# Opening of a cross-attention and FFN kernel: load order, place of the gate's treatment, and the engine that normalises the first two rows

## What was changed

The first two rows (0 and 1) are normalised by VectorE instead of GpSimd. Row 0's normalisation stands between the splits of k's and q's weights. Row 1's statistics, variance and normalisation move from the body of row -2 to the body of row -1 on VectorE, and its inverse standard deviation on GpSimd moves behind the rope sums of k. The loads of ctx, k's weight and x for row 0 are issued ahead of the six constants, in that order. On ScalarE the gate's tanh moves behind the rounding of k's weight, and on VectorE its product with the output bias moves behind the split of q's weight; VectorE's own wait for the constants is gone (the later stage of the stream waits for them through the gate).

```diff
--- before.py
+++ after.py
@@ -226,10 +226,11 @@
 
         @block.sync
         def _(sp):
-            for dst, src in ((identity, ident), (cos_sb, cos), (sin_sb, sin), (causal_sb, causal)):
-                sp.dma_start(dst[:], src).then_inc(consts_loaded, 16)
-            sp.dma_start(gate[:, :], g_xattn.to_broadcast([P, 1])).then_inc(consts_loaded, 16)
-            sp.dma_start(gate_bo[:, :], bo.to_broadcast([P, D])).then_inc(consts_loaded, 16)
+            def load_consts():
+                for dst, src in ((identity, ident), (cos_sb, cos), (sin_sb, sin), (causal_sb, causal)):
+                    sp.dma_start(dst[:], src).then_inc(consts_loaded, 16)
+                sp.dma_start(gate[:, :], g_xattn.to_broadcast([P, 1])).then_inc(consts_loaded, 16)
+                sp.dma_start(gate_bo[:, :], bo.to_broadcast([P, D])).then_inc(consts_loaded, 16)
 
             def load_weight(n):
                 if n >= 2:
@@ -294,9 +295,10 @@
                 store_x2(b + -1)
                 load_ctx(b + 3)
 
+            load_ctx(Batch(0))
             load_weight(0)
-            load_ctx(Batch(0))
             load_x(Batch(0))
+            load_consts()
             load_weight(1)
             load_weight(2)
             load_weight(3)
@@ -363,10 +365,13 @@
                                             ALU.subtract).then_inc(out_split, 1)
 
             def body(b):
-                for t in range(TT):
-                    normalise(b + 2, t)
+                if b.row >= 0:
+                    for t in range(TT):
+                        normalise(b + 2, t)
                 rope("k", b + 1, 0)
                 rope("k", b + 1, 1)
+                if b.row == -1:
+                    inverse_std(b + 2)
                 split_out(b + -1, 2)
                 rope("q", b + 1, 0)
                 split_out(b + -1, 3)
@@ -375,7 +380,8 @@
                 if not (b + 2).is_first:
                     split_ctx(b + 2)
                 split_out(b, 0)
-                inverse_std(b + 3)
+                if b.row > -2:
+                    inverse_std(b + 3)
                 split_out(b, 1)
 
             split_ctx(Batch(0))
@@ -387,8 +393,9 @@
 
         @block.scalar
         def _(act):
-            act.wait_ge(consts_loaded, 16 * CONSTS)
-            nc.scalar.activation(gate[:, :], gate[:, :], ACT.Tanh).then_inc(gate_ready, 1)
+            def gate_tanh():
+                act.wait_ge(consts_loaded, 16 * CONSTS)
+                nc.scalar.activation(gate[:, :], gate[:, :], ACT.Tanh).then_inc(gate_ready, 1)
 
             def round_weight(n):
                 name = list(weights)[n]
@@ -485,6 +492,7 @@
                         round_out(b, (s - 12) // 2)
 
             round_weight(0)
+            gate_tanh()
             round_weight(1)
             body(Batch(-2))
             round_weight(2)
@@ -495,8 +503,16 @@
 
         @block.vector
         def _(dve):
-            dve.wait_ge(gate_ready, 1)
-            nc.vector.tensor_scalar(gate_bo[:, :], gate_bo[:, :], gate[:, 0:1], None, ALU.mult).then_inc(gate_bo_ready, 2)
+            def scale_bo():
+                dve.wait_ge(gate_ready, 1)
+                nc.vector.tensor_scalar(gate_bo[:, :], gate_bo[:, :], gate[:, 0:1], None, ALU.mult).then_inc(gate_bo_ready, 2)
+
+            def normalise(b):
+
+                dve.wait_ge(rstd_ready, b.count(1, 1))
+                for t in range(TT):
+                    nc.vector.tensor_scalar(x_raw[:, t, :], x_raw[:, t, :], moments[:, t, 0:1], rstd[:, t:t + 1],
+                                            ALU.subtract, ALU.mult).then_inc(xn_ready, 1)
 
             def split_weight(n):
                 name = list(weights)[n]
@@ -640,21 +656,29 @@
                         round_ctx(b + 2)
                     if s in (11, 12):
                         add_residual(b + -1, s - 11)
-                        statistics(b + 3, s - 11)
-                    if s == 13:
+                        if b.row > -2:
+                            statistics(b + 3, s - 11)
+                    if s == 13 and b.row > -2:
                         variance(b + 3)
+                    if b.row == -1 and s == 0:
+                        for t in range(TT):
+                            statistics(b + 2, t)
+                        variance(b + 2)
+                    if b.row == -1 and s == 4:
+                        normalise(b + 2)
                     if s == 15:
                         rope_cos("k", b + 2, 0)
                         rope_sine("k", b + 2, 0)
 
-            dve.wait_ge(consts_loaded, 16 * CONSTS)
             first = Batch(0)
             round_ctx(first)
             for t in range(TT):
                 statistics(first, t)
             variance(first)
             split_weight(0)
+            normalise(first)
             split_weight(1)
+            scale_bo()
             body(Batch(-2))
             split_weight(2)
             body(Batch(-1))
```

## What the kernel has to compute

```python
def _layernorm(x, axis=-1, eps=1e-05):
    m = jnp.mean(x, axis=axis, keepdims=True)
    v = jnp.var(x, axis=axis, keepdims=True)
    return (x - m) / jnp.sqrt(v + eps)
...
    q = (Q @ Wq.T).reshape(b, s, N_HEADS, HEAD_DIM)
    k = (K @ Wk.T).reshape(b, s, N_HEADS, HEAD_DIM)
    v = (V @ Wv.T).reshape(b, s, N_HEADS, HEAD_DIM)
    q = apply_rope(q)
    k = apply_rope(k)
    # scores, padding and causal mask, softmax, product with v
    return out @ Wo.T + bo
...
x = x + jnp.tanh(g_xattn[0]) * _L0_xattn_ref(_layernorm(x, axis=-1), ctx_1024, ctx_1024, mask, Wq, Wk, Wv, Wo, bo)
x = x + jnp.tanh(g_ffn[0]) * _L0_ffn_ref(_layernorm(x, axis=-1), w_gate, w_up, w_down)
```

## The kernel as it stood

| quantity | value |
|---|---|
| time, median of 3 runs | 2413.91 us (2413.74 to 2414.47) |
| time of the profiled execution | 2415.12 us |
| its span | 2413.3 us |
| mean granted TensorE clock | 0.989 of full speed |
| busy share of the span, TensorE matmul | 97% |
| VectorE | 60% |
| ScalarE | 48% |
| GpSimd | 35% |
| DMA, data queue | 45.8% of 16 engines |

### Its profile

One profiled execution on the slowest core, in us unless ns is written; L12 is line 12 of the kernel. 1 busy time (PEld: TensorE's weight loads), 2 busy tenths in 40 slices (PEclk: granted clock), 3 DMA queues, 4 the chain that ended last, 5 costly groups with the idle time before them and its releaser, 6 DMA issues. The chain is left out here.

```text
span 2413.3 us, 51274 instructions
## 1 busy us (share of the span) xinstructions
PE 2331.2 (97%) x17786; PEld 2098.7 (87%) x17786; DVE 1448.3 (60%) x4629; ACT 1159.4 (48%) x3819; POOL 851.0 (35%) x838
## 2 busy tenths in 40 slices
PE   4999999999999999999968999999999999999999
PEld 4888888888888888888748999999999999999998
DVE  3667767776776666666635555555555555555554
ACT  2666666666676676666746222222222222222222
POOL 5766767767667667677410000000000000000000
PEclk9999999999999999999969999999999999999999
DMA  5887788888888888887833000000000000000100
GB/s 158 146 155 146 140 156 141 146 156 142 149 152 142 151 149 138 156 140 146 126 97 111 36 36 27 27 36 36 18 36 36 34 20 36 36 27 27 36 36 18
DMA packets 97411, 223.52 MB, mean 93 GB/s; under 512 B 16512, under 2 KB 21120, under 8 KB 96640
## 3 DMA queue, kind: packets, MB, share of 16 engines
q1 hardware_dynamic: 97152, 220.20, 45.8%
HBM read 85.92 MB, written 33.55 MB: 50 GB/s over the span
## 5 line engine op out<-in xcount | busy, mean ns | idle before, releaser
L961 ACT ACTIVATE th<-gu_ps 128x256 f32<-128x256 f32 x384 | 147.8, 385 | 772.5 <-PE gu_ps L1138 772.5
L1138 PE MATMUL gu_ps<-ffn_xt_hi,ffn_hi 128*128 128x256 f32 x3072 | 499.5, 284 | 7.6 <-issue 5.3
L1138 PE MATMUL gu_ps<-ffn_xt_lo,ffn_hi 128*128 128x256 f32 x3072 | 492.9, 283 | 0.0
L1138 PEld LDWEIGHTS gu_ps<-ffn_xt_hi,ffn_hi 128*128 128x128 f32 x3072 | 443.6, 190 | 37.9 <-issue 8.3
L1052 DVE SCALAR_TENSOR_TENSOR silu<-th,gu_ps 128x256 f32<-128x256 f32 x384 | 161.7, 421 | 499.3 <-ACT th L961 499.2
L408 ACT ACTIVATE prob<-prob,neg_max 128x128 f32<-128x128 f32 (+1 forms) x1024 | 452.2, 445 | 18.7 <-DVE neg_max L578 18.4
L1138 PEld LDWEIGHTS gu_ps<-ffn_xt_lo,ffn_hi 128*128 128x128 f32 x3072 | 423.4, 191 | 0.0
L941 POOL TENSOR_TENSOR ffn_rstd<-ffn_var_eps,ffn_minus_half 128x2 f32<-128x2 f32 x32 | 22.1, 690 | 1088.8 <-DVE ffn_var_eps L1034 1088.8
L423 ACT ACTIVATE probt<-probt_ps 128x384 f32<-128x384 f32 x384 | 188.5, 491 | 350.7 <-PE probt_ps L767 348.5
L578 DVE CUSTOM_DVE_ANT_0 prob<-score_ps,mask_sb 128x128 f32<-128x128 f32 (+1 forms) x1024 | 319.2, 348 | 16.9 <-PE score_ps L752 15.9
L1150 PE MATMUL down_ps<-ffn_hi,hid_lo 128*128 128x512 f32 x768 | 304.2, 396 | 0.0
(11 more groups left out here) (106 smaller groups left out, 5114.0 us busy)
## 6 DMA issues: line engine op xcount, KB each, us to landing
k_stack<-kt_hi SPq DMA_DIRECT2D x256, 128.0 KB, 4.5
q_stack<-qt_hi SPq DMA_DIRECT2D x256, 128.0 KB, 6.0
ctx_raw<-in_ctx_t SPq DMA_DIRECT2D x32, 512.0 KB, 5.2
x_raw<-in_x SPq DMA_DIRECT2D x32, 512.0 KB, 6.7
k_stack<-kt_lo SPq DMA_DIRECT2D x128, 128.0 KB, 4.6
q_stack<-qt_lo SPq DMA_DIRECT2D x128, 128.0 KB, 6.7
x_res<-in_x SPq DMA_DIRECT2D x32, 512.0 KB, 7.0
x_scratch<-x_res SPq DMA_DIRECT2D x32, 512.0 KB, 3.1
```

Source lines behind the costliest of these rows:

```text
L961: nc.scalar.activation(th[:, k % 2, :], gu_ps[k % 3][:, 0:S], ACT.Tanh, scale=0.5 * DEQ).then_inc(tanh_done, 1)
L1138: last = nc.tensor.matmul(gu_ps[k % 3][:, w * S:(w + 1) * S], weights[:, k, w, i * P:(i + 1) * P], xt[:, b.c, i, :], start=(n == 0), stop= ...
```

## On the chip

Run time stayed within half a per cent, down by 0.4%.

| | before | changed kernel |
|---|---|---|
| median of 6 runs | 2414.08 us (2412.7 to 2416.64) | 2405.12 us (2401.02 to 2406.48) |
| ratio to before | | 0.996, 95% interval 0.9948 to 0.9971 |
| profiled execution, its own time | 2415.12 us | 2401.02 us |
| its span, mean granted clock | 2413.3 us, 0.989 | 2399.2 us, 0.991 |

The changed kernel is 9.0 us faster by the medians. By the interval that is 7.0 to 12.6 us. The profiled execution of the changed kernel was the fastest of its six, so the two spans lie 14.1 us apart; the part on the reasons shows what of that belongs to the change.

A forecast was written before the change was run, and what follows sets the result against it. The first 60 us were taken as bound by latency in the chain to row 0's scores: rope sums ending 8.9 us earlier, less 0.4 for a slower clock, gain 8.5 us; 2413.9 - 8.5 = 2405.4 us, range 2401.5 to 2409.5.

The forecast's parts named there:

- first stage: Opening up to row 0's k projection: x lands some 5 us earlier, VectorE normalises it, projection starts near 22.6, 5.7 us earlier.
- second stage: From row 0's to row 1's k projection: GpSimd's 5.19 us vanish, rope sums start near 28.3, end near 43.8, 8.9 earlier.
- the opening is latency and passes on in full: First 60 us: bound by latency, so a microsecond taken out of the chain to row 0's scores moves everything behind it.
- both parts shorten one chain, and overlap: Opening: earlier loads and normalisation on VectorE act on one chain to row 0's scores, with a total gain of 8.5 us.
- q's weight still lands near 16.45: Loads of the opening: q's weight lands no earlier, since the bytes ahead are the same; rounded to 18.4, split to 20.7.
- taking row 1's normalisation off GpSimd shortens the second stage by 3.2 us: GpSimd before row 1's k projection: 5.19 us vanish, sums end 8.9 us earlier, 3.2 more than the first stage's 5.7.
- The allowance of 0.4 us for a slower clock around the new gaps: TensorE in the opening: 0.4 us taken off the gain because the clock is slower around its new gaps.

## Afterwards

### Why the prediction was right in its size and wrong in some of its steps

**The forecast.** The forecast was a gain of 8.5 us, 2405.4 us; measured were 2405.12 us and 9.0 us (ratio 0.996, interval 0.9948 to 0.9971), and 9.9 us (2405.59 against 2415.52) when the same kernel was run again on one chip. The main cause is that the chain from the first loads to the first score of row 0 is shorter: the first score stands at 53.5 us in place of 61.6, 8.1 us earlier (54.0, 7.6 us earlier, in the second run). All of this is there at the end of the first stage, row 0's k projection, which starts at 20.24 in place of 28.34: the large loads come first, so that x and q's weight land 5.6 and 2.2 us earlier, and row 0's normalisation no longer stands on the chain. The second stage, from there to row 1's k projection, did not get shorter.

**That the opening is latency and passes on in full: right for this change.** What was won before the first score was not lost behind it. Lines for the scores in the traces (duration ns min/median/max, first to last start us), of the kernel before:

```profile
L751 PE MATMUL score_ps<-k_stack,q_stack x512: 280/282/562, 61.6 to 1225.7; 96*128 96x256 f32 x171
```

and of the changed kernel:

```profile
L775 PE MATMUL score_ps<-k_stack,q_stack x512: 279/282/563, 53.5 to 1214.3; 96*128 96x256 f32 x171
```

The first score is 8.1 us earlier and the last one 11.4 us. It is no general rule: with row 1's normalisation put back on GpSimd the first score was 1.9 us later than in the changed kernel and the last one 4.3 us.

**That both parts shorten one chain, and overlap: right.** The prediction summed one chain and not two gains. With loads and gate moved alone the kernel gained 7.2 us (2407.9 against 2415.06), with the normalisation on VectorE alone 7.1 us (2407.95 against 2415.06). Their sum would be 14.3, and the whole change gives 9 to 10. The intervals of these times are 5 to 6 us wide; what shows the overlap beyond them is the start of row 0's k projection, 7.5 and 4.7 us earlier with the halves and 8.1 with both. So in the first stage the early loads carry nearly all of the gain, and VectorE adds 0.6 us to them.

**That q's weight still lands near 16.45: wrong by 2.2 us.** The argument was that the bytes ahead of it are the same. It was rounded from 14.27, and the k projection started at 20.24 in place of the forecast 22.6. The bytes are the same, but not the time in which they move. Windows of the opening before the change (busy time of the engines, then granted clock, DMA share, GB/s):

```profile
0.00:3.00 3.00, 0.00 (x0) 0.00 (x0) 0.00 (x0) 1.28 (x1) 0.30 (x5) 1.00 0.28 71
3.00:6.00 3.00, 0.00 (x0) 0.00 (x0) 0.00 (x0) 0.00 (x0) 0.00 (x0) 1.00 0.82 218
6.00:9.00 3.00, 0.00 (x0) 0.00 (x0) 0.00 (x0) 0.06 (x1) 0.00 (x0) 1.00 0.76 289
```

and after it:

```profile
0.00:3.00 3.00, 0.00 (x0) 0.00 (x0) 0.00 (x0) 1.28 (x1) 0.30 (x5) 1.00 0.37 101
3.00:6.00 3.00, 0.00 (x0) 0.00 (x0) 0.69 (x1) 0.00 (x0) 0.55 (x1) 1.00 1.03 421
6.00:9.00 3.00, 0.00 (x0) 0.00 (x0) 0.65 (x2) 1.91 (x1) 1.80 (x1) 1.00 1.01 383
```

With the six small constants first the transfers ran at 218 and 289 GB/s while each was issued some 0.45 us behind the other; with ctx, the weight and x first they ran at 421 and 383, and the constants were issued behind them in that time. With only the loads and the gate put back, the rates were 225 and 305 and q's weight was rounded from 16.61 again. Whether the size of the constants' transfers or the pace of their issue held the rate down, no run separates.

**That taking row 1's normalisation off GpSimd shortens the second stage by 3.2 us: wrong.** The forecast had GpSimd's 5.19 us vanish, the rope sums run from 28.3 to 43.8 and end last, and ctx_lo of row 1 follow them, which by its own terms ends near 46.1 (43.8 and the 2.34 us of ctx_lo). With the sums 8.9 us earlier than before, that is 3.2 us more than the 5.7 of the first stage. Measured, ctx_lo ended at 47.76 and row 1's k projection started 7.3 us earlier, 0.8 less than the first stage had won. Two things took the place of the 5.19 us.

First, the rope sums did end near the forecast, at 43.3, but by luck: they started at 26.34, 2.0 us earlier than forecast, and took 16.9 us in place of 15.5, mainly because the first two stood beside VectorE's split of v's weight and took 3.42 us in place of 1.42 (the last section). Second, they did not end last. TensorE waited 3.1 us for row 1's normalised x, since GpSimd computes row 1's inverse standard deviation behind the rope sums of k, at 35.38. This held up the v projection and with it ctx_hi, and ctx_lo waited 2.1 us for it. That this wait set ctx_lo is shown by the run in which the inverse standard deviation was moved ahead of the second rope half of k: the wait fell to 0.60 us, ctx_lo followed the rope sums without a gap, and row 1's k projection started at 46.28 in place of 48.28 beside it. Both together explain for the most part why row 1's normalisation on GpSimd costs so little up to there: with it put back, the projection started at 48.95, only 1.1 us later than the changed kernel's 47.86, though GpSimd spent 4.86 us ahead of its rope sums.

**The allowance of 0.4 us for a slower clock around the new gaps: too small for the one behind the wait for x.** The wait for x leaves TensorE idle from 34.9 to 38.0, and the granted clock is at its half level (1.2 of 2.4 GHz) from near its end for about three microseconds. In the run with the inverse standard deviation moved, where this wait was 0.60 us and the clock stayed full, TensorE did the same work, from row 1's transposes to its wait for ctx_lo, in 5.5 us (6.0 with another wait of 0.5), in the change beside it in 6.7: the gap's clock cost about 1.1 us, an estimate from these two traces. Windows of the changed kernel:

```profile
38.00:41.00 3.00, 3.00 (x10) 2.57 (x11) 1.12 (x2) 0.00 (x0) 2.92 (x4) 0.55 1.09 134
...
48.00:51.00 3.00, 3.00 (x15) 3.00 (x16) 2.03 (x6) 0.00 (x0) 0.96 (x2) 0.51 1.09 161
```

The kernel before has such stretches too, one behind its wait for ctx_lo and one, from about 86 to 89 us, that the changed kernel has not, whose two traces show the full clock from 60 to 100 us:

```profile
55.00:60.00 5.00, 4.82 (x28) 4.85 (x29) 2.19 (x7) 0.00 (x0) 2.54 (x3) 0.66 1.07 127
...
80.00:90.00 10.00, 8.12 (x68) 5.80 (x67) 6.26 (x28) 7.82 (x29) 4.67 (x4) 0.83 1.07 163
```

What the missing stretch is worth was not measured. From row 1's k projection to the first score the kernel before took 6.4 us and the changed one 5.6. The clock was at its half level about as long in both (3.3 and 3.1 us); 0.4 us of these 0.8 are idle time of TensorE right before the first score, which only the kernel before has.

**What the forecast did not see: row 0's pass is about 2 us shorter.** From the first score to ctx_lo of row 2 it took 22.0 us before and 19.9 and 19.7 us in the two runs of the changed kernel. GpSimd cannot write the k operand of row 1 before the DMAs of row 0's second half of k have read it. Before:

```profile
70.02 0.61 POOL L346 CAST kt_hi<-rope_sum 128x512 fp32r<-128x512 f32 x1 [5.39 <-DMA k_stack<-kt_hi]
```

after:

```profile
59.75 0.61 POOL L348 CAST kt_hi<-rope_sum 128x512 fp32r<-128x512 f32 x1 [2.55 <-DMA k_stack<-kt_hi]
```

This is 10.3 us earlier, where the first score is 8.1 us earlier. These six DMAs took 7.1 to 9.0 us from issue to landing before and 5.8 to 7.3 after. In the run with the inverse standard deviation moved they took 7.2 to 9.1 us again, GpSimd waited until 61.31, and the 1.2 us won up to the first score were lost; its time of 2404.69 us is the same as 2405.59 within the intervals. In this time the DMA engines were equally busy but moved less. The same window in the change again, and with the inverse standard deviation moved:

```profile
54.00:60.00 6.00, 6.00 (x54) 6.00 (x53) 5.51 (x17) 2.27 (x11) 4.21 (x4) 1.00 1.06 188
...
54.00:60.00 6.00, 6.00 (x55) 6.00 (x54) 4.96 (x20) 2.85 (x12) 2.30 (x2) 1.00 1.06 127
```

Both have a DMA share of 1.06, but the one moved 188 GB/s and the other 127; the kernel before moved 131 from 64 to 70 us. Why the six DMAs are quicker in one order than in the other stays open. In the four kernels where the six DMAs were slowest (medians 8.0 to 8.3 us: the kernel before, the one with loads and gate alone, the one with row 1 back on GpSimd, and the one with the inverse standard deviation moved) x of row 2 was issued some 3.5 us ahead of q's stacks, in the others (6.1 to 7.8 us) directly ahead of them. But the two groups differ in more: the stacks of k's first half were issued 12.4 to 12.5 us ahead of those of the second in the slow ones, 13.5 to 13.8 in the others. No run changed either alone.

**The offsets.** The forecast summed 5.7 us in the first stage, 3.2 in the second and 0.4 off for the clock. Measured were 8.1 in the first and a loss of 0.8 in the second; 0.8 came back up to the first score, and some 2 more in row 0's pass, which the forecast did not have. These sum to 10.1 us in the traces, where the medians give 9.0 and 9.9. That the total lies 0.5 us from the forecast in the first comparison and 1.4 in the second is in part luck, because the errors cancel.

**Not part of the gain.** The profiled spans lie 14.1 us apart, and 13.3 with the second run of the changed kernel, where the medians give 9.0 and 9.9. Of the 14.1 us, 10.2 are there when ctx_lo of row 2 starts, 1.2 come in the rest of the attention phase and 2.7 after its last score. Executions of the changed kernel with a mean granted clock of 0.991 took 2401.0 to 2402.9 us, those with 0.989 or 0.990 took 2404.7 to 2406.5, and both profiled ones were of the first kind. Most of the last 2.7 us lie in the join of the two phases, which the change does not touch: from the last score to the FFN's first product 36.7 us passed before and 34.2 after; in the other traces it was 34.6 or 36.7 to 36.8. What the unprofiled executions lose, and where, no trace shows. The Trainium skill, page "TensorE: Matmul & The Clock Gate", section "What's actually happening", says that the number of matmuls at the lower clock differs from run to run of one kernel; the eleven executions of the changed kernel agree in that their mean clock and their time move together.

### What to carry to other kernels

In an opening bound by latency, follow the chain engine by engine and ask at each step which wait ends last after the change, not only which one shrinks: two halves that each gave 7 us gave 9 to 10 together, and 5.19 us taken off GpSimd left the second stage 0.8 us longer. Issue what the first computation needs ahead of small constants, and place what consumes the constants behind it in each engine's order. A short instruction (0.71 us) in a queue behind 9 us of other work can hold up the largest engine; but moving it won 2 us locally, and one row later its trace was 1.2 us behind, so a local gain has to be followed to the next resource that is shared, here DMAs that free a buffer. The price of an operation is not its duration in one trace: the normalisation on GpSimd took 5.79 us beside another engine's work and 4.14 us alone.

### What the runs showed of the hardware that had not been expected

VectorE normalised two 128x512 tiles in 1.00 us at the start, but row 1's two took 1.80 us (1.72 with the inverse standard deviation moved) while GpSimd was adding the rope sums.

GpSimd's first two rope sums took 3.42 us in the changed kernel and 1.42 us with row 1 on GpSimd. In the changed kernel VectorE was running the split of v's weight, with two inputs in SBUF, beside them:

```profile
26.18 2.28 DVE L520 TENSOR_TENSOR wv_lo<-v_sb,wv_hi 128x2048 fp32r<-128x2048 f32 x1
```

The split ended at 28.46, and two sums of 0.71 us from there end at 29.88; they ended at 29.76. The Trainium skill, page "SBUF — State Buffer", section "SBUF: two separate sides", says that VectorE and GpSimd share one pair of ports as an exclusive lock, held for a whole instruction, and that a VectorE operation with two SBUF inputs takes it against a GpSimd operation that reads SBUF. By that rule the sums wait until the split ends, and the trace agrees to 0.12 us. The two sums that follow beside the split of o's weight agree as closely: in the kernel before they ended at 64.63 where the split's end and 1.42 us give 64.75, in the changed kernel at 57.20 where they give 57.33.

The same reading fits GpSimd's normalisation of row 0, two tiles. In the kernel before it began beside VectorE's split of q's weight, which ran until 20.68; it ended at 24.69 and took 5.79 us. With row 0 put back on GpSimd it began 3 us ahead of that split and took 4.14 us, and 4.14 us from 20.68 end at 24.82. So about 1.65 us of what the change seemed to take off GpSimd there was waiting, and not work.

Where GpSimd had begun first the traces do not show an exclusive hold. In the kernel before it began row 1's normalisation at 33.04 and VectorE the split of v's weight at 33.99: the split took its usual 2.28 us, and GpSimd 5.19 in place of 4.14. With row 1 put back on GpSimd the two began at 27.16 and 27.39, and both took longer, 4.86 and 2.67 us. The measurement decides: which of two such operations is held up, and for how long, depended here on which began first, but the one that began first was not safe from the other.
